# Corner products, first solution and last head scalings in another order, in a two-layer kernel on eight cores

## The chip, the cores and the metric

The kernel runs on the 8 cores of one Trainium2 chip. Each core takes one of 8 sequences of 256 tokens with 128 features, with all weights, and no core talks to another. The metric is the device time in microseconds of the slowest core.

## The reference, cut to what matters

The program is four sub-layers, each wrapped in two layer norms and a residual: `x = x + LN(f(LN(x)))`. The first is a gated delta rule (linear attention with a state), the second a small feed-forward layer, the third causal attention with 16 heads, the fourth a mixture of 8 experts. The change touches the first sub-layer and its seam to the second:

```
def step(Sst, inp):                      # one token, each of 16 heads of 64
    q_t, k_t, v_t, g_t, b_t = inp
    Sst = Sst * jnp.exp(g_t)[..., None, None]
    kv = jnp.einsum('bhkv,bhk->bhv', Sst, k_t)
    delta = (v_t - kv) * b_t[..., None]
    Sst = Sst + k_t[..., None] * delta[..., None, :]
    o = jnp.einsum('bhkv,bhk->bhv', Sst, q_t)
h_ = o * jax.nn.silu(z)
h_ = h_ * jax.lax.rsqrt(mean(h_ * h_) + EPS) * norm_weight
x = x + LN(h_ @ W_out.T)
x = x + LN(ffn(LN(x)))                   # relu(s * W1 + b1), 64 x 16 inner units
```

## The kernel before, in words

There is no scheduler. Each engine (TensorE, VectorE, ScalarE, GpSimd, SyncE) runs one written list of instructions in order, and the lists meet in semaphores. The 8 banks of PSUM are handed out by a helper, `banks.take`: a product is put into a bank named by `at=`, or else into the next one in turn, and TensorE waits in `begin` until the bank's last content has been read out (`used`). A `filled` semaphore tells the reader that a product is there.

**The delta rule in chunks.** The 256 tokens are 4 spans of 64, each of 2 chunks of 32. VectorE first solves a triangular system for all chunks (until L1367), which leaves the inverses of the 32x32 diagonal blocks. TensorE then makes the corner block that joins the two chunks of a span, in two products: `cross_in` (key products times the upper inverse, L499) and, from it, `cross_out` (L502). `corners(first=C, second=D)` issues the first of span C and the second of span D, alternating. Between the two, ScalarE empties `cross_in` (`keep_cross`, through `evacuate`, L961). ScalarE also spreads the 32x32 inverses into the 64x64 inverse `T64` (`spread_inverse`, L1076, two instructions a call), and VectorE adds the corner (`join`, L1386), which needs `cross_out` and the spread, and releases the semaphore `inverse` for that span.

**The first solution and the state.** `from_values(C)` multiplies the inverse of span C with its values (L515), `from_state(C)` adds the part that comes from the state, ScalarE moves the sum out of PSUM (`evacuate("u..")`, L961), `to_state(C)` makes the state's update (L515) and VectorE's `carry` adds it (L1400, L1403). `keys_on_state` and `queries_on_state` (L534) multiply the state; ScalarE's `keep_state` (L961) empties the first of them. So spans follow one another in a chain. `values_of(3, 2)` and `values_of(3, 3)` are the last two of four tap products for the values of span 3 (L426); `keep_v` (L1035) takes them through the activation. ScalarE's list goes on with a table load (L1089) and two scalings of `wout` (L1091, L1114).

**The seam.** For each span VectorE multiplies the output by the gate (`gate`, L1418 to L1425), ScalarE squares it (L1098), VectorE sums (`sum_squares`, L1429), ScalarE takes the root (`roots`, L1102, L1104) and VectorE scales the heads (`scale_heads`, L1433). TensorE transposes the result (`tail_turn`, L340), ScalarE empties it (`keep_turned`, L1108), and `tail_out` multiplies by `wout` (L609): spans 0 and 1 for the first 128 tokens (g=0), 2 and 3 for the other 128 (g=1). Then come a layer norm and the residual (L112, L114, L118, L120, L1444), the next layer norm (L125), its transpose (`ffn_norm`, L340), the first feed-forward product (`ffn_hidden`, L630), ScalarE's activation of it (`ffn`, L1146), and the second product (`ffn_out`, bias L638, then L642).

Of the kernel before, what the change touches and what calls it, by code (L numbers as in the profile page):

```python
# [7 lines left out]
ALU = mybir.AluOpType  # L8
# [7 lines left out]
WIDTH = 128  # L16
# [115 lines left out]
def sandwich(nc, ins, out):  # L132
    with ExitStack() as ctx:
# [18 lines left out]
        banks = Banks(nc, ctx)  # L152
# [170 lines left out]
        with nc.Block() as block:  # L323
            @block.tensor
            def _(pe):
# [3 lines left out]
                def begin(name, **how):  # L329

                    ps = banks.take(name, **how)
                    for sem_of, value in banks.free_at(name):
                        pe.wait_ge(sem_of, value)
                    return ps
# [148 lines left out]
                def corners(first=None, second=None):  # L483

                    if first is not None:
                        ps_in = begin(f"cross_in{first}", at=(5, 6, 0, 1)[first])
                    if second is not None:  # L490
                        ps_out = begin(f"cross_out{second}", at=(4, 2, 7, 3)[second])
                        pe.wait_ge(T_turned, 2)
                        pe.wait_ge(*banks.used_at(f"cross_in{second}"))
                    for x, (r, n) in enumerate((r, n) for r in range(REP) for n in range(KT)):
                        at = slice(x * CH, (x + 1) * CH)
                        for s in range(SIDES):
                            upper, lower = quad(2 * s), quad(2 * s + 1)
                            if first is not None:
                                last_in = nc.tensor.matmul(ps_in[lower, at], kk_cross[upper, lane(r, n, first), :],  # L499
                                                           T_rows[upper, lane(r, n, first), :], start=True, stop=True)  # L500
                            if second is not None:
                                last_out = nc.tensor.matmul(ps_out[upper, at], Z_cross[lower, second, at],  # L502
                                                            TT[lower, lane(r, n, second), :], start=True, stop=True)
                    if first is not None:
                        last_in.then_inc(banks.filled(f"cross_in{first}"), 1)
                    if second is not None:
                        last_out.then_inc(banks.filled(f"cross_out{second}"), 1)
# [11 lines left out]
                def from_values(C, at):  # L519


                    ps = begin(f"u{C}", at=at)
                    pe.wait_ge(inverse, C + 1)
                    pe.wait_ge(*banks.used_at(f"v{C}"))
                    last = of_spans(lambda s: ps[side(s), :], lambda s, n, r: T64[side(s), lane(r, n, C), :], V[:, C, :], last_of=(C == 0))
                    if C == 0:
                        last.then_inc(banks.filled(f"u{C}"), 1)
# [40 lines left out]
                corners(first=1)  # L568
                values_of(3, 2)
                corners(first=2, second=0)  # L570
                corners(first=3, second=1)
                values_of(3, 3)
                from_values(0, 5)
                corners(second=2)
                pe.wait_ge(*banks.used_at("keys0"))
                to_state(0)
# [21 lines left out]
                def tail_turn(g):  # L598
                    for C in (2 * g, 2 * g + 1):
                        pe.wait_ge(h_ready, C + 1)  # L600
                        transposed(f"hT{C}", Z[:, C, :], 4)

                def tail_out(g):
                    ps = begin(f"delta{g}")
                    pe.wait_ge(scaled, 2)
                    for C in (2 * g, 2 * g + 1):
                        pe.wait_ge(*banks.used_at(f"hT{C}"))
                    for n in range(VT):
                        last = nc.tensor.matmul(ps[:, 0:WIDTH], HT[:, n, g * PART:(g + 1) * PART], wout[:, n ^ 1, :],  # L609
                                                start=(n == 0), stop=(n == VT - 1))  # L610
                    last.then_inc(banks.filled(f"delta{g}"), 1)
# [12 lines left out]
                def ffn_hidden(g):  # L624
                    pe.wait_ge(*banks.used_at(f"fT{g}"))
                    for i in range(2):
                        ps = begin(f"hid{g}{i}")
                        for j in range(4):
                            c = (4 * i + j) * PART
                            last = nc.tensor.matmul(ps[:, j * PART:(j + 1) * PART], win_rep[:, c:c + PART], fxT[g][:],  # L630
                                                    start=True, stop=True)
                        last.then_inc(banks.filled(f"hid{g}{i}"), 1)
# [122 lines left out]
                    nc.tensor.matmul(ps[:, 0:WIDTH], gatesT[g][:], be_rows[:], start=True, stop=True  # L755
                                     ).then_inc(banks.filled(f"be{g}"), 1)

                tail_turn(1)
                ffn_norm(0)
                ffn_hidden(0)  # L760
                tail_out(1)
                ffn_out(0)
                ffn_norm(1)
# [189 lines left out]
            def _(act):  # L953
# [116 lines left out]
                def spread_inverse(first, last):  # L1070

                    act.wait_ge(T_turned, 2)
                    for b in (1, 0):
                        nc.scalar.activation(by_span(T64, first, last)[:, :, :, b * CH:(b + 1) * CH], by_span(TT, first, last),  # L1076
                                             ACT.Copy, scale=of_chunk[:, b:b + 1]).then_inc(halves, 1)

                keep_cross(0)
                keep_cross(1)  # L1080
                spread_inverse(0, 1)
                keep_cross(2)
                keep_cross(3)
                spread_inverse(1, 2)
                spread_inverse(2, SPANS)
                keep_v(2)
                evacuate("u0", U[:, 0, :])
                keep_v(3)
                act.preload_act_table_set("natural_log_exp_and_others")  # L1089
                act.wait_ge(in_out, 16)  # L1090
# [34 lines left out]
                keep_turned(1)  # L1125
                squares(2)
                squares(3)
                roots(2)
                roots(3)

                def tail_turn(g):
                    for C in (2 * g, 2 * g + 1):
# [56 lines left out]
                                         ).then_inc(banks.used(f"gT{g}"), 1)  # L1189

                norm_delta.run_root(act, 0)
                tail_turn(1)
                norm_f.run_root(act, 0)
                keep_norm("fT", 0)
                ffn(0, 0)
                ffn(0, 1)
                norm_delta.run_root(act, 1)
# [67 lines left out]
            def _(dve):  # L1265
# [185 lines left out]
                def add_shift(norm, g):  # L1451
# [4 lines left out]
                    else:  # L1456
# [19 lines left out]
                gate(2)  # L1476
                gate(3)
                sum_squares(2)
                dve.wait_ge(*banks.filled_at("ffn_bias"))
                nc.vector.tensor_tensor(out_bias[:], banks.tile("ffn_bias")[0:1, 0:WIDTH], bout_row[:], ALU.add  # L1480
                                        ).then_inc(banks.used("ffn_bias"), 1)
                dve.wait_ge(*banks.used_at("ffn_bias"))
                dve.sem_inc(bias_row)
                sum_squares(3)

                def norm_moments(norm, g, res, added):
                    dve.wait_ge(res, g + 1)
# [4 lines left out]
                    norm.run_output(dve, g, xn[:, g, :], x_res[:, g, :]).then_inc(normed, 1)  # L1492

                add_moments(norm_delta, 0, "delta0")
                scale_heads(2)
                add_output(norm_delta, 0, "delta0", res_delta)
                norm_moments(norm_f, 0, res_delta, norm_delta)
                scale_heads(3)
                norm_output(norm_f, 0, f_normed)

                dve.wait_ge(in_ffn, 16 * 6)
                nc.vector.tensor_tensor(ffn_shift[:], ffn_cols[:, 3, :], ffn_cols[:, 0, :], ALU.mult).then_inc(ffn_prep, 1)
# [235 lines left out]
```

## Time and profile before

| what | value |
|---|---|
| median of 3 timed runs | 170.17 us (169.99 to 170.24) |
| profiled execution's own time | 170.14 us |
| span of its slowest core, core 6 | 168.1 us |
| spans of cores 0 to 7 | 166.9, 166.9, 167.0, 166.9, 166.7, 166.7, 168.1, 167.5 us |
| mean granted TensorE clock, cores 0 to 7 | 0.931, 0.922, 0.932, 0.933, 0.919, 0.919, 0.923, 0.923 |
| core 6: TensorE matmul, weight load, VectorE, ScalarE, GpSimd busy | 126.0, 95.5, 99.2, 88.0, 43.6 us |

The time is the span of the slowest core and some 2.0 us around it. Times in the rows count from the first instruction of the core in question. Two stretches matter here: 50 to 64 us (corners and first solution) and 80 to 98 us (the seam).

### The profile page before, as it was taken

The page shows a single profiled execution, that of the slowest core. Times are in us where ns is not written, and L with a number is a line of the kernel's source. Part 1 is how long each engine was busy: PE and PEld are TensorE (multiplying, and loading weights), DVE is VectorE, ACT ScalarE, POOL GpSimd, SP SyncE. Part 2 cuts the span into 40 slices and gives each one's busy share as a digit, 9 for nine tenths or more (in the row PEclk, how much of TensorE's full clock was granted, in tenths as well). Part 3 has the DMA queues.
Part 4 walks back from the last instruction along what each step waited for, and adds up shares of the span by engine and source line. Part 5 has one row for each costly group of instructions (what it writes and reads, how often), then busy time and mean ns, then how long its engine had stood idle before and what let it go on. Part 6 is the DMA issues. An engine that isn't in the chain of part 4 may idle for free.

```text
span 168.1 us, 4313 instructions; the slowest of 8 cores (166.7 to 168.1 us)
## 1 busy us (share of the span) xinstructions
PE 126.0 (75%) x1714; PEld 95.5 (57%) x1714; DVE 99.2 (59%) x296; ACT 88.0 (52%) x267; POOL 43.6 (26%) x40
## 2 busy tenths in 40 slices
PE   0680683999919999999538968978998969996610
PEld 0460631533505689888417966947977958973200
DVE  3278698999999422457941161376355354616883
ACT  3355459996303785234742638189616968422201
POOL 7100549999930993700000000000000000000000
PEclk9998579999995799999995799999999999999985
DMA  4999999904600000000000000000000000000000
GB/s 93 150 323 266 327 298 292 297 16 142 236 0 4 4 4 4 0 4 4 0 0 4 0 0 2 4 2 0 4 0 0 0 4 2 0 0 0 0 20 16
DMA packets 5415, 10.59 MB, mean 63 GB/s; under 512 B 1098, under 2 KB 3732, under 8 KB 5268
## 3 DMA queue, kind: packets, MB, share of 16 engines
q1 hardware_dynamic: 5396, 10.32, 20.8%
q8 instruction: 14, 0.23, 0.5%
q14 instruction: 5, 0.04, 0.1%
HBM read 10.19 MB, written 0.13 MB: 61 GB/s over the span
## 4 chain that ended last, share of the span: by engine, by line
PE 38%; DVE 16%; POOL 12%; ACT 11%; issue 6%; DVEq 0%; POOLq 0%
PE psum L515 7%; PE psum L707 6%; POOL M_tiles L894 5%; POOL yk_yq L903 4%; PE psum L659 4%; ACT yk_yq L1166 3%; PE psum L725 2%; PE psum L642 2%; PE psum L534 2%; PE psum L630 2%; DVE mixed L1589 2%; PE psum L499 2%; DVE yk_yq L1527 2%; PE psum L683 2%; PE psum L694 1%
## 5 line engine op out<-in xcount | busy, mean ns | idle before, releaser
L426 PE MATMUL psum<-M_tiles,xnT_pad 128*64 128x512 f32 x64 | 16.8, 642 | 3.3 <-POOL M_tiles L894 3.3
L1166 ACT ACTIVATE yk_yq<-yk_yq,least 128x128 f32<-128x128 f32 (+1 forms) x32 | 14.2, 446 | 4.6 <-DVEq L1533 4.5
L1527 DVE CUSTOM_DVE_ANT_0 yk_yq<-psum,BK 128x128 f32<-128x128 f32 (+1 forms) x32 | 10.2, 355 | 5.0 <-PE psum L683 2.7
L1360 DVE TENSOR_TENSOR psum<-psum,D 128x31 f32<-128x31 f32 (+15 forms) x31 | 10.8, 349 | 1.1
L707 PE MATMUL psum<-D,T_tiles 128*128 128x64 f32 x96 | 11.2, 274 | 0.0
L1356 DVE TENSOR_TENSOR D<-D,psum 128x31 f32<-128x31 f32 (+15 forms) x31 | 10.5, 338 | 1.1
L707 PEld LDWEIGHTS psum<-D,T_tiles 128*128 128x128 f32 x96 | 11.0, 192 | 0.0
L426 PEld LDWEIGHTS psum<-M_tiles,xnT_pad 128*64 128x64 f32 x64 | 4.2, 144 | 9.6 <-issue 8.6
L894 POOL TENSOR_TENSOR M_tiles<-M_tiles,wqkv 128x1024 f32<-128x1024 f32 x4 | 9.3, 2377 | 0.3 <-POOLq L888 0.3
L515 PE MATMUL psum<-V,D 64*64 64x64 f32 x256 | 9.1, 220 | 0.0
L659 PE MATMUL psum<-xnT_pad,wqkv 128*128 128x128 f32 x64 | 8.2, 280 | 1.2 <-ACT xnT_pad L961 1.2
L961 ACT ACTIVATE M_tiles<-psum 128x512 f32<-128x512 f32 x7 | 4.0, 591 | 9.4 <-PE psum L534 5.7
L515 PEld LDWEIGHTS psum<-V,D 64*64 64x64 f32 x256 | 8.2, 135 | 1.2 <-issue 1.0
L694 PE MATMUL psum<-ident,yk_yq 128*128 128x128 f32 x48 | 7.0, 276 | 2.0 <-ACT yk_yq L1166 2.0
L392 PE MATMUL psum<-yk_yq 64*32 64x64 f32 x128 | 3.9, 310 | 6.2 <-ACT yk_yq L1000 6.2
L659 PEld LDWEIGHTS psum<-xnT_pad,wqkv 128*128 128x128 f32 x64 | 7.5, 192 | 1.7 <-ACT xnT_pad L961 1.5
L683 PE MATMUL psum<-D 64*128 64x128 f32 x96 | 7.0, 285 | 1.0 <-DVE D L1508 1.0
L1175 ACT ACTIVATE T_tiles<-psum 128x256 f32<-128x256 f32 (+1 forms) x16 | 7.2, 477 | 0.5 <-PE psum L694 0.5
L1508 DVE COPY D<-psum 128x512 f32<-128x512 f32 x6 | 4.1, 690 | 5.6 <-PE psum L659 5.3
L683 PEld LDWEIGHTS psum<-D 64*128 64x128 f32 x96 | 5.8, 187 | 2.7 <-DVE D L1508 1.3
L694 PEld LDWEIGHTS psum<-ident,yk_yq 128*128 128x128 f32 x48 | 5.4, 143 | 3.3 <-issue 3.2
L1146 ACT ACTIVATE T_tiles<-psum,ffn_shift,ffn_cols 128x128 f32<-128x128 f32 x16 | 6.0, 462 | 2.4 <-PE psum L630 2.4
(225 smaller groups left out, 304.2 us busy)
## 6 DMA issues: line engine op xcount, KB each, us to landing
M_tiles<-in_v_taps SPq DMA_DIRECT2D x1, 2048.0 KB, 12.6
BK<-in_distance_rows SPq DMA_DIRECT2D x1, 2048.0 KB, 21.2
wqkv<-in_wv SPq DMA_DIRECT2D x1, 512.0 KB, 7.0
wz<-in_wz SPq DMA_DIRECT2D x1, 512.0 KB, 14.0
win_rep<-in_win_rep SPq DMA_DIRECT2D x1, 512.0 KB
w_out<-in_wout_rep SPq DMA_DIRECT2D x1, 512.0 KB
wout<-in_wout SPq DMA_DIRECT2D x1, 512.0 KB, 16.5
BK<-in_wp SPq DMA_DIRECT2D x1, 512.0 KB, 15.2
```

Source lines behind the costliest of these rows:

```text
L426: last = nc.tensor.matmul(banks.tile(f"v{C}")[side(s), :], xnT_pad[:, C * SP + tap:(C + 1) * SP + tap], by_half(wv_taps[:, tap, :], s), st ...
L515: last = nc.tensor.matmul(ps(s)[:, own(n, r)], weights(s, n, r), right[side(s), own(n, r)], start=first and (n, r) == OWN_ORDER[0], stop=l ...
L659: last = nc.tensor.matmul(ps[:, j * PART:(j + 1) * PART], w[:, c:c + PART], axT[g][:], start=True, stop=True)
L683: last = nc.tensor.matmul(banks.tile(f"s{g}{i}")[:, c:c + PART], qT[g][at, tile, :], kT[b][at, tile, :], start=True, stop=True)
L694: last = nc.tensor.transpose(ps[:, e * TOKENS + b * PART:e * TOKENS + (b + 1) * PART], probs[j % AHEAD][:, e, c], ident[:])
L707: last = nc.tensor.matmul(ps[:, head(n)], PT[:, m, b * PART:(b + 1) * PART], AV[b][:].rearrange("p j n -> p (j n)")[:, head(m)], start=(b ...
L894: nc.gpsimd.tensor_tensor(wv_taps[:, tap, :], wv_taps[:, tap, :], wqkv[:, 2 * KEYS:], ALU.mult).then_inc(v_scaled, 1)
L1166: last = nc.scalar.activation(piece, piece, ACT.Exp, scale=-1.0, bias=least[j % AHEAD][:, e:e + 1], accum_out=sums[g][:, pair(j).start + 2 ...
L1175: nc.scalar.activation(PT[:, pair(j), cols], banks.tile(f"P{g}{j}")[:] .rearrange("p (e n) -> p e n", e=2)[:, :, cols], ACT.Copy).then_inc ...
L1356: nc.vector.tensor_tensor(part, B_ch[:, r, r + 1:CH].unsqueeze(1).to_broadcast(size), T_ch[:, 0:r + 1, r].unsqueeze(2).to_broadcast(size), ...
L1360: nc.vector.tensor_tensor(below, below, part, ALU.subtract).then_inc(T_steps, 1)
L1527: last = nc.vector.tensor_tensor_reduce(probs[j % AHEAD][:, e, 0:cols], banks.tile(name)[:, e * TOKENS:e * TOKENS + cols], bias[:, pair(j) ...
```

## The change

It does five things. (1) `cross_out` of spans 2 and 3 go to banks 6 and 1 instead of 7 and 3. (2) TensorE's `from_values(0)` moves ahead of the last pair of corner calls and of `values_of(3, 3)`. (3) ScalarE spreads span 1's inverse before it empties `cross_in` 2 and 3, and then moves span 0's solution out before it spreads spans 2 and 3 and takes the values of span 2. (4) At the seam TensorE transposes spans 2 and 3 (`tail_turn(1)`) after the first feed-forward product of g=0 instead of before its norm's transpose, and ScalarE empties these transposes after the norm's. (5) ScalarE's roots of spans 2 and 3, VectorE's sum and scalings for them, and the row `out_bias`, move behind steps of the g=0 norms.

```
-                        ps_out = begin(f"cross_out{second}", at=(4, 2, 7, 3)[second])
+                        ps_out = begin(f"cross_out{second}", at=(4, 2, 6, 1)[second])
...
                 corners(first=2, second=0)
+                from_values(0, 5)
                 corners(first=3, second=1)
                 values_of(3, 3)
-                from_values(0, 5)
                 corners(second=2)
...
-                tail_turn(1)
                 ffn_norm(0)
                 ffn_hidden(0)
+                tail_turn(1)
                 tail_out(1)
...
                 keep_cross(0)
                 keep_cross(1)
                 spread_inverse(0, 1)
+                spread_inverse(1, 2)
                 keep_cross(2)
                 keep_cross(3)
-                spread_inverse(1, 2)
+                evacuate("u0", U[:, 0, :])
                 spread_inverse(2, SPANS)
                 keep_v(2)
-                evacuate("u0", U[:, 0, :])
                 keep_v(3)
...
                 squares(2)
                 squares(3)
-                roots(2)
-                roots(3)
...
                 norm_delta.run_root(act, 0)
-                tail_turn(1)
+                roots(2)
+                roots(3)
                 norm_f.run_root(act, 0)
                 keep_norm("fT", 0)
+                tail_turn(1)
                 ffn(0, 0)
...
                 sum_squares(2)
-                (out_bias: wait, add, release)
-                sum_squares(3)
                 add_moments(norm_delta, 0, "delta0")
-                scale_heads(2)
+                sum_squares(3)
                 add_output(norm_delta, 0, "delta0", res_delta)
                 norm_moments(norm_f, 0, res_delta, norm_delta)
-                scale_heads(3)
+                scale_heads(2)
                 norm_output(norm_f, 0, f_normed)
+                scale_heads(3)
+                (out_bias: wait, add, release)
```

## Rows read from the trace of the kernel before

**Rows 1.** The profile page, its first line.

```profile
span 168.1 us, 4313 instructions; the slowest of 8 cores (166.7 to 168.1 us)
```

**Rows 2.** Chain of waits, core 6, 48 to 100: start, length, engine, tile, line.

```profile
52.40 1.91 PE psum L426 x4
...
56.26 0.38 ACT chunk_tiles L961
56.65 2.02 ACT D L1076 x4
58.66 0.49 ACT V L1035
...
59.89 2.01 PE psum L515 x64
...
64.12 1.84 PE psum L515 x62
...
82.92 0.70 DVE ssq L1429
...
84.71 0.36 DVE x_res L1444
...
85.81 0.61 DVE Z L1433
...
87.16 0.60 ACT HT L1108
...
88.28 0.36 DVE xn L125
...
89.52 3.78 PE psum L630 x16
...
96.09 2.00 PE psum L642 x16
```

**Rows 3.** Timeline of TensorE, core 6: start, length, instructions, idle before.

```profile
56.15 1.41 PE L426 MATMUL psum<-M_tiles,xnT_pad 128*64 128x512 f32 x4
...
59.20 0.69 PE L502 MATMUL psum<-D,chunk_tiles 32*32 32x32 f32 x32 [0.56 <-ACT V L1035]
...
81.05 2.02 PE L609 MATMUL psum<-wout,HT 128*128 128x128 f32 x16 [0.83 <-ACT HT L1108]
```

**Rows 4.** The same of core 7.

```profile
51.49 1.08 PE L426 MATMUL psum<-M_tiles,xnT_pad 128*64 128x512 f32 x4
...
56.10 1.02 PE L426 MATMUL psum<-M_tiles,xnT_pad 128*64 128x512 f32 x2 [1.14 <-issue]
...
58.99 1.15 PE L515 MATMUL psum<-V,T_tiles 64*64 64x64 f32 x32 [0.17 <-ACT V L961]
```

**Rows 5.** Timeline of VectorE, core 6: the first join.

```profile
55.58 0.48 DVE L1386 SCALAR_TENSOR_TENSOR D<-psum,of_chunk,D 128x256 f32<-128x256 f32 x1
```

**Rows 6.** Timeline of ScalarE, core 6.

```profile
60.13 1.28 ACT L1089 ACT_TABLE_LOAD   x1
61.43 1.06 ACT L1091 ACTIVATE wout<-wout 128x1024 f32<-128x1024 f32 x1
63.04 0.60 ACT L961 ACTIVATE M_tiles<-psum 128x512 f32<-128x512 f32 x1 [0.55 <-PE psum L534]
...
91.69 1.50 ACT L1146 ACTIVATE T_tiles<-psum,ffn_shift,ffn_cols 128x128 f32<-128x128 f32 x4 [2.23 <-PE psum L630]
```

**Rows 7.** Busy time by stretch: core 6 (twice), core 7, core 4.

```profile
core 6: us, PE busy (x) PEld busy (x) DVE busy (x) ACT busy (x) POOL busy (x), PEclk, DMA share, GB/s
50.10:56.80 6.70, 6.31 (x198) 4.26 (x200) 5.77 (x5) 2.48 (x7) 2.32 (x2) 0.50 0.01 2
87.60:94.30 6.70, 5.25 (x23) 4.96 (x24) 0.59 (x3) 3.22 (x11) 0.00 (x0) 0.50 0.01 2
...
50.10:56.00 5.90, 4.60 (x198) 2.81 (x199) 5.68 (x5) 4.07 (x10) 1.61 (x1) 1.00 0.01 3
...
85.10:91.80 6.70, 4.22 (x17) 3.53 (x18) 1.09 (x4) 1.75 (x7) 0.00 (x0) 0.50 0.01 2
```

More of the change, by code:

```diff
@@ L490, in corners @@
                     if second is not None:
-                        ps_out = begin(f"cross_out{second}", at=(4, 2, 7, 3)[second])
+                        ps_out = begin(f"cross_out{second}", at=(4, 2, 6, 1)[second])
                         pe.wait_ge(T_turned, 2)
@@ L570, in _ @@
                 corners(first=2, second=0)
+                from_values(0, 5)
                 corners(first=3, second=1)
                 values_of(3, 3)
-                from_values(0, 5)
                 corners(second=2)
@@ L756, in moe_shift @@
                                      ).then_inc(banks.filled(f"be{g}"), 1)
-                tail_turn(1)
                 ffn_norm(0)
                 ffn_hidden(0)
+                tail_turn(1)
                 tail_out(1)
@@ L1081, in _ @@
                 spread_inverse(0, 1)
+                spread_inverse(1, 2)
                 keep_cross(2)
                 keep_cross(3)
-                spread_inverse(1, 2)
+                evacuate("u0", U[:, 0, :])
                 spread_inverse(2, SPANS)
                 keep_v(2)
-                evacuate("u0", U[:, 0, :])
                 keep_v(3)
@@ L1127, in _ @@
                 squares(3)
-                roots(2)
-                roots(3)
                 def tail_turn(g):
@@ L1191, in _ @@
                 norm_delta.run_root(act, 0)
-                tail_turn(1)
+                roots(2)
+                roots(3)
                 norm_f.run_root(act, 0)
                 keep_norm("fT", 0)
+                tail_turn(1)
                 ffn(0, 0)
@@ L1478, in _ @@
                 sum_squares(2)
[L1479 to L1484, printed above, removed]
                 def norm_moments(norm, g, res, added):
@@ L1494, in _ @@
                 add_moments(norm_delta, 0, "delta0")
-                scale_heads(2)
+                sum_squares(3)
                 add_output(norm_delta, 0, "delta0", res_delta)
                 norm_moments(norm_f, 0, res_delta, norm_delta)
+                scale_heads(2)
+                norm_output(norm_f, 0, f_normed)
                 scale_heads(3)
-                norm_output(norm_f, 0, f_normed)
+                dve.wait_ge(*banks.filled_at("ffn_bias"))
+                nc.vector.tensor_tensor(out_bias[:], banks.tile("ffn_bias")[0:1, 0:WIDTH], bout_row[:], ALU.add
+                                        ).then_inc(banks.used("ffn_bias"), 1)
+                dve.wait_ge(*banks.used_at("ffn_bias"))
+                dve.sem_inc(bias_row)
                 dve.wait_ge(in_ffn, 16 * 6)
```

## The prediction

> **What bounds the kernel now.** I read the spans of the cores first. Core 6 sets the time: its span is 168.1 us, the others' are 166.7 to 167.5 [rows 1], and the profiled execution took 170.14 us, so some 2.0 us lie around the span. The median of the timed runs is 170.17, so I take the profiled execution as a usual one.
>
> Then the chain of waits of core 6 over the two stretches [rows 2]. In the first, 50 to 64, TensorE carries nearly all of it. Its one stall is on ScalarE: the third `cross_in` is emptied (56.26), four spreading instructions follow (56.65, 2.02 us), then the values of span 2 leave bank 7 (58.66), and only then can the `cross_out` of span 2 start at 59.20 in that bank, after 0.56 us of idle TensorE [rows 3]. `to_state(0)` begins at 59.82 within the piece of 59.89, and the first `from_state` at 64.1. From there to 79 TensorE is the bound with holes of 0.3 us, so what is late at 64 is late at 79.
>
> In the second stretch, 80 to 98, the chain goes from engine to engine: last sum of squares (82.92), residual (84.71), scaling of span 3's heads (85.81), emptying of its transpose (87.16), then only the root and output of the next norm (88.28), and the first feed-forward product of g=0 (89.52, 3.78 us). The norm's own work waits in ScalarE's and TensorE's lists behind that of spans 2 and 3. The second feed-forward product ends at 98.09.
>
> Last the granted clock of both stretches [rows 7]. On core 6 it was 0.50 (1.2 GHz) from 50.1 to 56.8, after TensorE had stood idle for VectorE's solve. On core 7 it was 1.00 (2.4 GHz) over the same stretch. From 87.6 to 94.3 core 6 had 0.50, core 4 from 85.1 to 91.8. Its price: one `values_of` takes 1.91 us on core 6 [rows 2] and 1.08 on core 7 [rows 4].
>
> **Part 1, corners and first solution: no gain on TensorE, a loss behind it.** `from_values(0)` now stands before the last pair of corner calls. It waits for the first join, which VectorE ran from 55.58 to 56.06 on core 6 [rows 5] directly behind its own list, not behind TensorE; no reordering makes it earlier. The two pairs of corner calls of before ran from 54.31 to 56.15 [rows 2, 3], 0.92 each. So TensorE is through the first pair at 55.2 and now idles to 56.15, 0.95 us, where it had the second pair. On core 7 it gets there about 53.2 and idles nearly 3 us; before it worked there until 55.0 and then idled 1.14 us with nothing waited for ("issue") [rows 4], which this hole swallows.
>
> From 56.15 on, at full clock: first solution 1.1 (the same form takes 1.15 with its tail [rows 4]), pair of corners 0.9 as an upper bound, `values_of(3, 3)` 1.0, `cross_out` of span 2 0.6 (0.69 with its tail [rows 3]). That is 59.75: `to_state(0)` starts at 59.8, as before on core 6. The 0.56 us that the freed bank 7 gives back has been paid with 0.95 us of hole less 0.4 us of `values_of` that is now past the slow clock. On core 7 it is 59.5 to 59.8 against 58.99 [rows 4], 0.5 to 0.8 later.
>
> ScalarE comes next. It now waits for the `cross_in` of span 3 (about 58.3), and behind that wait stand the first solution's emptying, the spread of spans 2 and 3 (two instructions, 1.3 us), two activations of values (0.5 each, [rows 2]), the table load 1.28 and the first `wout` scaling 1.06 [rows 6]. 58.35 + 0.3 + 0.5 + 1.3 + 1.0 + 1.28 + 1.06 = 63.8. The state product that it must then empty (63.04 before, after 0.55 us idle [rows 6]) is emptied from 63.8 to 64.4, and `from_state(1)` starts at 64.5. The join of span 2, which needs that spread (60.5), ends near 61.0, and bank 6, now its bank, is what `from_values(1)` wants at 60.9: 0.1 to 0.3 us, within the same 64.5. So without any change of the clock the first stretch costs core 6 0.4 us (64.1 to 64.5), core 7 0.9, and all cores meet at 64.1 to 64.5, where only core 6 was before.
>
> The clock makes it more. The hole sits where TensorE had just begun to work again after the solve. On cores that were at 1.00 here I expect it to fall, on cores at 0.50 to stay there some 3 us longer. The cold price: `values_of` +0.9 [rows 2, 4], and up to as much for the first solution, for which no row at 0.50 exists: between 1.1 and 2.2, and I take 1.8, by the ratio of `values_of` in those rows. With both cold until about 59: 56.15 + 1.8 + 0.9 + 1.1 + 0.6 = 60.6 for `to_state(0)`; 4.25 us later (59.85 to 64.1 before) `from_state(1)`, at 64.9. That is +0.8 on the slowest core, my value. The ends are 0.0 (core 7's path with a warm clock, 64.1) and +2.0 (clock low to 62).
>
> The Trainium skill ("TensorE: Matmul & The Clock Gate", Part 1: The HAM clock gate) says that the slow clock is the default state and activity releases it. Rows 7 agree as far as they go: 0.50 after the solve's idle time. By that rule the hole costs, by its absence the stretch would cost only the 0.4 us.
>
> **Part 2, the seam: a gain, partly handed back.** The product by `wout` ends at 83.07 [rows 3]. Its moments no longer wait for the last sum (until 83.62): 0.45 us, so the residual starts at 84.26 instead of 84.71 [rows 2]. The moments of the next norm follow (0.36 + 0.15 + 0.5), at 85.3 its root (0.5, two ScalarE instructions), the output 0.36: it ends at 86.3 instead of 88.64, 2.3 us earlier, since the scalings, transposes and emptyings of spans 2 and 3 are out of its way. The first feed-forward product starts at 87.0 instead of 89.5.
>
> But ScalarE's activations of it, 8 at 0.375 (four take 1.50 [rows 6]), which ran beside that product before, now stand behind the emptying of two transposes that TensorE makes only after the whole product. With the slow clock over all of it: 87.1 + 3.7 (product) + 2.0 (two transposes of 4, 1.1 warm) + 0.65 (emptying, 0.60 in [rows 2]) + 2.0 (`tail_out`, 2.02 [rows 3]) + 0.4 (bias) + 2.0 (96.09 [rows 2]) = 97.85, against 98.09: -0.25; the 8 activations (93.4 to 96.4) just fit beside it. If the clock comes back half way, as it may since the work there is denser than before, the product takes 2.9, the transposes 1.1: 96.3 to 96.9, a gain of 1.2 to 1.7. I take -0.35 for the core that ends last: cores meet this seam at the clock of cores 4 and 6 [rows 7], and the worst placed of eight decides. `out_bias`, `roots` and the scalings of spans 2 and 3 are hidden: ready before 88, wanted after 90. The bank changes of the seam are free (banks 4 to 7 are read out by 82).
>
> **The sum.** 170.14 + 0.8 - 0.35 = 170.6 us.
>
> **The rivals.**
> (a) Faster. The clock is not hurt by the hole and returns earlier in the seam: +0.4 on core 6 and -1.2, -0.8 in all, 169.4. For it: core 7 held 1.00 through 1.14 us of idle time [rows 4], and the norm's output really is 2.3 us earlier. Against: core 7's hole becomes nearly 3 us. It decides from the point at which activity in the seam starts before 87.5.
> (b) The two cancel: the first stretch +0.8 to +1.1, the seam -1.0, 170.2 within 0.3. For it: a core that comes late to the seam gets the clock back sooner in its work.
> (c) The clock stays low to 62 or falls a second time: +2.0 and -0.6, 171.5. For it: 6.7 us at 0.50 on core 6 although TensorE was busy for 6.31 of them [rows 7].
>
> **Chances.** Forecast 0.40, its own range 170.3 to 171.0; (a) 0.28; (b) 0.21; (c) 0.11. What a measurement tells from no change is 0.2%, 0.34 us. The forecast is slower by more than that in nine of ten, (c) always, (a) nearly always faster, (b) same in three of four with the rest split evenly: faster 0.30, same 0.22, slower 0.48. The range of 8 in 10 runs from the middle of (a), 169.2, to (c), 171.6.
>
> **What would show it.** Right: an idle piece of TensorE before the first solution (L515), ended by the join (L1386) at 56.1; ScalarE busy without gap from 58.3 to the state product's emptying, at 63.8 or later; `from_state(1)` at 64.5 to 65.2 on the slowest core; more of 50 to 60 at 0.50; f's norm output at about 86.3 plus that shift, its first activation (L1146) not before 91. Wrong: a first solution that starts before 55.5, a granted clock of 1.00 on all cores from 56 on, or activations that start beside the feed-forward product.

## The result

The changed kernel takes 181.37 us (median of four runs, 180.59 to 182.17) against 170.20 (169.99 to 170.24) for the kernel before on the same chip: ratio 1.0671, 95% interval 1.0617 to 1.0725. The prediction, 170.6 with a range of 169.2 to 171.6, was wrong. Ratios and their intervals, here and below, leave out executions in which one half of the chip ran slower than the other or that lay well above their kernel's fastest, so a ratio need not be the quotient of the two medians. The first things to read are the page's span, its row of the granted clock and its costliest groups. This is the page of the changed kernel: busy us, share of the span and number of instructions of each engine; the granted clock in 40 equal slices, in tenths; and one group of instructions with its count, its busy us, the mean ns of one and the idle time before.

```profile
span 178.6 us, 4313 instructions; the slowest of 8 cores (169.4 to 178.6 us)
...
PE 139.0 (78%) x1714; PEld 105.9 (59%) x1714; DVE 99.4 (56%) x296; ACT 88.2 (49%) x267; POOL 42.7 (24%) x40
...
PEclk9999696999975599999969999999999755556965
...
L707 PE MATMUL psum<-D,T_tiles 128*128 128x64 f32 x96 | 17.6, 368 | 0.0
```

The kernel executes as many instructions as before. Its new low stretch of the clock is at the right: slices 32 to 36, about 140 to 164 us, where the diff changes nothing. There stand the value products of the attention sub-layer (L707) for the second 128 tokens (g=1), and over the whole kernel one L707 takes 368 ns where it took 274. The page of before has this line:

```profile
L707 PE MATMUL psum<-D,T_tiles 128*128 128x64 f32 x96 | 11.2, 274 | 0.0
```

One core of the eight, core 3, has a span of 169.4 us; the other seven have 176.5 to 178.6.

The busy time by stretch of the changed kernel: core 2 (twice), core 4 (twice), core 3 (columns as in [rows 7]):

```profile
core 2: us, PE busy (x) PEld busy (x) DVE busy (x) ACT busy (x) POOL busy (x), PEclk, DMA share, GB/s
51.70:61.80 10.10, 8.33 (x200) 4.86 (x196) 4.57 (x5) 5.02 (x12) 6.96 (x5) 0.50 0.01 3
140.50:164.20 23.70, 23.70 (x103) 21.71 (x103) 5.24 (x23) 6.78 (x19) 0.00 (x0) 0.50 0.00 0
...
85.20:91.90 6.70, 5.21 (x23) 4.91 (x24) 2.20 (x8) 0.83 (x4) 0.00 (x0) 0.50 0.01 2
139.90:160.10 20.20, 20.20 (x93) 19.24 (x94) 3.75 (x17) 5.70 (x16) 0.00 (x0) 0.50 0.00 0
...
139.90:160.10 20.20, 17.58 (x120) 13.55 (x118) 10.66 (x45) 8.36 (x27) 0.00 (x0) 1.00 0.00 0
```

Over the same 20.2 us core 4 (0.50) did 93 products without any gap, core 3 (1.00) did 120 and had 2.6 us idle. The granted clock is what these rows show to differ between the two cores. The chain of waits of core 2, the one that ended last:

```profile
54.36 1.77 issue
56.13 1.97 PE psum L515 x32
...
59.10 1.91 PE psum L426 x4
...
62.01 2.01 PE psum L515 x64
...
66.24 1.84 PE psum L515 x62
...
89.18 3.67 PE psum L630 x16
...
96.99 2.00 PE psum L642 x16
...
140.33 6.79 PE psum L707 x32
...
149.25 6.72 PE psum L707 x32
...
158.66 3.73 PE psum L725 x16
```

Two things are to be seen. The first `from_state` starts at 66.24 where it started at 64.12 [rows 2]: 2.1 us lost in the stretch that the diff touches, slowest core against slowest core. And from 140 on the same products take twice what they took: 6.79 us for 32 of L707. Here is the timeline of TensorE on core 6 of the kernel before, at that place:

```profile
138.33 0.63 PE L694 MATMUL psum<-ident,yk_yq 128*128 128x128 f32 x4 [1.38 <-ACT yk_yq L1166]
...
139.32 3.76 PE L707 MATMUL psum<-D,T_tiles 128*128 128x64 f32 x32
...
144.25 3.68 PE L707 MATMUL psum<-D,T_tiles 128*128 128x64 f32 x32
```

And the timeline of TensorE of the changed kernel: core 4 at the seam and at this place, then core 3:

```profile
86.33 0.48 PE L340 MATMUL psum<-ident,xn 128*128 128x128 f32 x1 [3.29 <-DVE xn L125]
87.17 3.78 PE L630 MATMUL psum<-xnT_pad,win_rep 128*128 128x128 f32 x16 [0.37 <-ACT xnT_pad L961]
...
95.53 2.05 PE L642 MATMUL psum<-w_out,T_tiles 128*128 128x128 f32 x16
...
137.82 0.63 PE L694 MATMUL psum<-ident,yk_yq 128*128 128x128 f32 x4 [1.38 <-ACT yk_yq L1164]
...
138.81 6.19 PE L707 MATMUL psum<-D,T_tiles 128*128 128x64 f32 x32
...
139.63 0.63 PE L694 MATMUL psum<-ident,yk_yq 128*128 128x128 f32 x4 [1.38 <-ACT yk_yq L1164]
```

The hole ahead of the transposes of L694 is 1.38 us on all three, before and after, on the core whose clock falls (core 4, at 139.8) and on the one whose clock doesn't (core 3). So the length of the hole does not tell them apart, nor do the products around it. The question for the experiments was what does.

### The profile page after: what moved, and what is told of

It reads as the page before. It is cut to its first block, busy times and chain, and to the rows that moved or that the text cites. A ratio compares the mean times of both kernels' runs of the same rounds, so it can differ in the third digit from the quotient of the medians.

```text
span 178.6 us, 4313 instructions; the slowest of 8 cores (169.4 to 178.6 us)
## 1 busy us (share of the span) xinstructions
PE 139.0 (78%) x1714; PEld 105.9 (59%) x1714; DVE 99.4 (56%) x296; ACT 88.2 (49%) x267; POOL 42.7 (24%) x40
## 4 chain that ended last, share of the span: by engine, by line
PE 60%; DVE 18%; ACT 11%; issue 6%; DMA 1%; POOL 1%; DVEq 0%; ACTq 0%; POOLq 0%
PE psum L426 10%; PE psum L707 10%; PE psum L515 8%; PE psum L659 3%; ACT yk_yq L1164 3%; PE psum L725 3%; DVE yk_yq L1292 3%; PE psum L609 2%; PE psum L642 2%; PE psum L534 2%; PE psum L340 2%; PE psum L630 2%; DVE mixed L1589 2%; PE psum L694 2%; DVE yk_yq L1527 2%
## 5 line engine op out<-in xcount | busy, mean ns | idle before, releaser
L426 PE MATMUL psum<-M_tiles,xnT_pad 128*64 128x512 f32 x64 | 18.9, 710 | 3.2 <-POOL M_tiles L894 3.2
L707 PE MATMUL psum<-D,T_tiles 128*128 128x64 f32 x96 | 17.6, 368 | 0.0
L707 PEld LDWEIGHTS psum<-D,T_tiles 128*128 128x128 f32 x96 | 17.4, 284 | 0.0
L1527 DVE CUSTOM_DVE_ANT_0 yk_yq<-psum,BK 128x128 f32<-128x128 f32 (+1 forms) x32 | 10.2, 355 | 5.0 <-PE psum L683 2.7
L515 PE MATMUL psum<-V,D 64*64 64x64 f32 x256 | 9.9, 231 | 1.8 <-issue 1.8
L515 PEld LDWEIGHTS psum<-V,D 64*64 64x64 f32 x256 | 9.0, 145 | 2.0 <-issue 1.9
L694 PE MATMUL psum<-ident,yk_yq 128*128 128x128 f32 x48 | 7.9, 301 | 2.0 <-ACT yk_yq L1164 2.0
L694 PEld LDWEIGHTS psum<-ident,yk_yq 128*128 128x128 f32 x48 | 6.3, 159 | 3.3 <-issue 3.2
L1042 ACT ACTIVATE T_tiles<-psum,tail 128x64 f32<-128x64 f32 x32 | 6.7, 425 | 2.1 <-PE psum L441 2.1
L392 PE MATMUL psum<-yk_yq 64*32 64x64 f32 x128 | 3.4, 283 | 5.4 <-ACT yk_yq L1000 5.4
L1542 DVE TENSOR_TENSOR M_tiles<-psum,recip 128x512 f32<-128x512 f32 x4 | 2.8, 692 | 8.5 <-PE psum L707 8.5
## 6 DMA issues: line engine op xcount, KB each, us to landing
wz<-in_wz SPq DMA_DIRECT2D x1, 512.0 KB, 13.8
BK<-in_wp SPq DMA_DIRECT2D x1, 512.0 KB, 13.8
```

The costliest lines, as they stand in the source:

```text
L426: last = nc.tensor.matmul(banks.tile(f"v{C}")[side(s), :], xnT_pad[:, C * SP + tap:(C + 1) * SP + tap], by_half(wv_taps[:, tap, :], s), st ...
L515: last = nc.tensor.matmul(ps(s)[:, own(n, r)], weights(s, n, r), right[side(s), own(n, r)], start=first and (n, r) == OWN_ORDER[0], stop=l ...
L694: last = nc.tensor.transpose(ps[:, e * TOKENS + b * PART:e * TOKENS + (b + 1) * PART], probs[j % AHEAD][:, e, c], ident[:])
L707: last = nc.tensor.matmul(ps[:, head(n)], PT[:, m, b * PART:(b + 1) * PART], AV[b][:].rearrange("p j n -> p (j n)")[:, head(m)], start=(b ...
L1527: last = nc.vector.tensor_tensor_reduce(probs[j % AHEAD][:, e, 0:cols], banks.tile(name)[:, e * TOKENS:e * TOKENS + cols], bias[:, pair(j) ...
```

## Theory and rivals

The theory is that whether a hole brings a fall depends on where it lies relative to the clock's earlier changes. As a measure I take, for each core, the time from the clock's last rise (the end of its low stretch in the seam, 89 to 97 us) to the first L707 product of g=1, called the distance. Before it was 44.72 to 46.05 us on the eight cores, and none fell. In the changed kernel core 3 had 46.06 and did not fall; the others had 46.43, 46.44, 46.57, 46.73, 46.76, 46.84 and 47.61, and all fell. The change lengthens it in the seam: on core 4 the clock rises at 91.9 before and at 92.0 after, but the second feed-forward product, 2.05 us long both times, starts at 94.63 before and 95.53 after, so more is left to do behind the rise. TensorE of core 4 of the kernel before, timeline:

```profile
94.63 2.05 PE L642 MATMUL psum<-w_out,T_tiles 128*128 128x128 f32 x16
```

The rivals: (r1) one part of the change does harm by itself (its order of banks or lists), wherever the clock stands; (r2) the late fall follows from the time that was lost earlier, by mere lateness; (r3) it is chance, and comes with the chip or the run.

## Experiments

**Each half alone.** `p1_corners` has the banks, TensorE's order and ScalarE's order of the first stretch, without the seam. `p2_seam` has only the seam.

```diff
 # p1_corners: the hunks at 488, 568 and 1079 alone
+at=(4, 2, 6, 1)[second]            # corners
+from_values(0, 5)                  # ahead of corners(first=3, second=1)
+spread_inverse(1, 2)               # ahead of keep_cross(2)
+evacuate("u0", U[:, 0, :])         # ahead of spread_inverse(2, SPANS)
 # p2_seam: the other hunks alone
```

> Parts 1 to 3 of the change alone (banks, first solution, spreads), the seam as before. Theory A (the late fall of the clock at 140 us comes from where the hole before the value products of g=1 lies after the last rise near 93 us, and only the seam part moves that): no late fall, time from the last rise to those value products 44.7 to 46.1 us on every core as before, 50 to 64 us later by 0.8 to 1.3, so 171.0 to 171.6 us. Rival B (the hole in front of the first solution is what ends in the long fall, by more load or a later rise): late fall here too, 179 to 182 us.

> Parts 4 and 5 alone (transposes of spans 2 and 3 behind the first feed-forward product, roots, sums and scalings moved), corners and first solution as before. Theory A: the last rise now comes at an earlier place of the work, the value products of g=1 start 46.4 us or more after it on most cores, the clock falls there and stays at 0.50 for about 20 us: 178.5 to 181 us. Rival B: no late fall, and the seam gains 0.3 to 1: 169.2 to 170.0 us.

Measured: `p1_corners` 181.87 us (173.41 to 182.08), its six single runs at 173.41, 174.26 and four at 181.8 to 182.1; `p2_seam` 178.07 (177.83 to 178.50). For `p1_corners` the expectation, 171.0 to 171.6 without a late fall, failed. Its profiled execution was the one of 173.41, itself above that range and without a late fall; its distances are 45.78 to 46.04, just short of where falls were seen. In the four long ones one to three cores took 178.3 to 180.1 us at a mean granted clock of 0.84 to 0.86, the others 167.0 to 171.1. None of the four was traced, so that these cores had the same late fall is likely, not shown. `p2_seam` came out a little under its range of 178.5 to 181. On `p2_seam` seven cores fell (46.45 to 47.20, and 47.53), core 4 at 47.92 did not; its span is 165.6 us beside 174.4 to 175.8 of the six others that stayed low some 20 us. The busy time by stretch of `p2_seam`, core 1 and core 4:

```profile
138.70:159.00 20.30, 20.30 (x94) 19.34 (x94) 4.13 (x17) 6.08 (x17) 0.00 (x0) 0.50 0.00 0
...
138.70:153.70 15.00, 13.27 (x97) 10.82 (x96) 6.54 (x26) 6.13 (x19) 0.00 (x0) 1.00 0.00 0
```

So the seam alone brings the fall, and the first stretch alone probably does in some executions, though they share no edit: this speaks against r1. `p2_seam` is not late anywhere (its seven cores reach L707 at 136.9 to 138.0, those of the kernel before at 137.9 to 139.3) and falls: against r2.

**Only the distance.** `before_delay` is the kernel before with three VectorE products of 128x512 that nobody reads, ahead of an unchanged step at 109 us, long after the rise and long before the hole.

```diff
                 add_output(norm_fo, 1, "ffn1", res_ffn)
+                for n in range(3):
+                    nc.vector.tensor_tensor(V[:, n, :], SQ[n], SQ[n], ALU.mult)
```

> The kernel before with three extra VectorE products of 128x512 (about 0.6 us each) ahead of the first score's finishing, at 109 us: nothing else is changed. Theory A: the distance from the last rise to the value products of g=1 grows by 1.8 us, from 44.7 to 46.1 to 46.5 to 47.9, into the range in which seven cores of the changed kernel fell, so the clock falls near 141 us on most cores: 179 to 182 us. If the distance doesn't matter: 171.9 to 172.1 us.

Measured: 182.20 us (180.26 to 182.38), ratio 1.0649 (1.0565 to 1.0732), just above the 179 to 182 of the theory and far from the 172 of its rival. Nothing of the change is in it, so r1 can't explain this fall. Its busy time by stretch, core 1 (distance 47.26) and core 2 (48.95):

```profile
142.90:163.10 20.20, 20.20 (x93) 19.25 (x93) 4.17 (x17) 6.12 (x17) 0.00 (x0) 0.50 0.00 0
...
142.90:163.10 20.20, 17.66 (x120) 13.63 (x118) 10.59 (x44) 8.36 (x27) 0.00 (x0) 1.00 0.00 0
```

Five cores with 47.13 to 47.40 fell (spans 177.5 to 180.1), three with 48.95, 48.95 and 49.18 did not (171.3 to 172.9). These three had the same delay and came later still: lateness does not bring it, the place does.

**A longer shift.** `p2_delay` is `p2_seam` with the same three products.

> The seam of the change and the three extra VectorE products (1.8 us) at 109 us. With the seam alone six cores had the value products of g=1 at 46.4 to 47.6 us after the last rise and fell there; a core at 47.9 didn't. Position theory: with 1.8 us more they lie at 48.3 to 49.4, past the stretch in which falls were seen, and most cores don't fall: 170.8 to 171.6 us, faster than the 178 of the seam alone though it does more; a core that now comes into the bad stretch from below may still give single runs of 179. If a long time since the rise is what counts: 179.5 to 181 in every run.

Measured: 180.61 (180.28 to 181.49): the expectation of about 171 failed. The distances came out at 49.43 to 50.47, longer than I had aimed for. Core 7 at 49.43 held its clock, the seven from 49.57 on fell. Busy time by stretch, core 0 and core 7:

```profile
140.80:161.10 20.30, 20.30 (x94) 19.34 (x94) 4.17 (x17) 5.96 (x17) 0.00 (x0) 0.50 0.00 0
...
140.80:161.10 20.30, 16.93 (x116) 13.18 (x115) 10.72 (x46) 8.20 (x26) 0.00 (x0) 1.00 0.00 0
```

All profiled cores whose hole was left as it is:

| kernel | distances without a fall | distances with a fall |
|---|---|---|
| before | 44.72 to 46.05 (8 cores) | none |
| changed | 46.06 (1) | 46.43 to 47.61 (7) |
| p1_corners | 45.78 to 46.04 (8) | none |
| p2_seam | 47.92 (1) | 46.45 to 47.53 (7) |
| before_delay | 48.95 to 49.18 (3) | 47.13 to 47.40 (5) |
| p2_delay | 49.43 (1) | 49.57 to 50.47 (7) |

The 48 cores sort without an exception, but by stretches, not by a threshold, and the stretches were read off these same cores: the second one, from 49.57 on, was not expected. The traces show what joins them. On the 19 cores that fell in the changed kernel, `p2_seam` and `before_delay` the fall itself comes 47.8 us behind the rise, and on the seven of `p2_delay` 51.2 us behind it. At that moment the L707 products of a falling core had been running for 0.2 to 1.6 us. Those of the 22 spared cores had been running for 1.7 us or more at both moments, or had not yet begun at 47.8. So the falls go with what TensorE was doing at one of two moments, counted from the rise.

That disposes of r3 as the cause of a given core's fall. What differs from one execution to the next is where the rise lies. The kernel before sits within half a microsecond of the first stretch of falls; in the comparisons with the kernels below it gave single runs of 178.6 to 181.2 us (12 of 60). In each of them one core, once two, took 176.7 to 179.2 us and the others 166.4 to 168.8. No trace of one exists, so that they are this same fall is likely, not shown.

**The hole filled.** In `after_fill`, `before_fill`, `p1_fill` and `p2_fill` TensorE does three products without use in the late hole; the values they leave are overwritten, the computation is unchanged. The three take 2.74 us in the traces, not the 1.3 us that was expected of them, and so reach over the end of the hole.

```diff
 # in turn(g, j), behind begin(...), ahead of pe.wait_ge(exped, ...)
+                    if (g, j) == (1, 5):
+                        for _ in range(3):
+                            nc.tensor.matmul(ps[:], wp[:, 0:PART], wp[:, 0:BANK], start=True, stop=True)
```

> The changed kernel with three extra TensorE products of 128x512 (1.3 us in all at full clock, results overwritten) in the hole before the sixth transposes of g=1, ahead of the wait for their exponentials. Theory A: TensorE is no longer idle there, so no core's clock falls at 140 us, L707 takes 0.28 us as before, and what is left is the first stretch and the seam: 170.8 to 172.3 us. Rival C (a limit on sustained load, which more matmuls make worse): the fall stays or comes earlier, 180 us or more.

> Control: the kernel before with the three extra TensorE products of after_fill in the same late hole. Theory A: no core of the kernel before fell there in its profiled run, so the filler has nothing to save and costs at most its own overhang: 170.0 to 170.7 us. If the filler shortens something else as well, it comes out under 169.5 and the reading of after_fill is in doubt.

> Corners and first solution of the change (parts 1 to 3) with the late filler: the price of the first stretch alone, without a late fall. By the run of these parts alone whose slowest core was 171.2 with no late fall: 172.0 to 173.8 us, 50 to 66 with more time at 0.50 than before (up to 13.7 us on one core). If the first stretch cost only the 0.4 us of the warm count: 170.6.

> The seam of the change (parts 4 and 5) with the late filler: the gain of the seam alone. Cores with the last rise early in the first feed-forward product gain 1.2 to 1.7, the worst placed 0.3: 168.9 to 169.9 us. If the seam gained nothing: 170.2.

| kernel | median, us | ratio to before | 95% |
|---|---|---|---|
| before_fill | 170.56 | 1.0007 | 0.9978 to 1.0035 |
| p2_fill | 169.76 | 0.9955 | 0.9919 to 0.9991 |
| p1_fill | 173.49 | 1.0174 | 1.0127 to 1.0221 |
| after_fill | 172.15 | 1.0134 | 1.0072 to 1.0196 |

All four met their expectations. The busy time by stretch of `after_fill`, core 3:

```profile
52.10:65.50 13.40, 11.33 (x266) 8.48 (x264) 5.42 (x6) 7.50 (x13) 8.73 (x7) 0.50 0.02 4
139.90:160.10 20.20, 18.51 (x127) 14.61 (x126) 9.67 (x43) 9.46 (x30) 0.00 (x0) 1.00 0.00 1
```

No core of the four traces fell at 140, although six cores of `after_fill` (46.65 to 47.43) and others of the two halves had distances at which all had fallen. (L707 starts 3.1 us behind the first filler product and 2.4 behind the start of the hole without it; even counted from the hole's start, two cores of `after_fill` and three of `p2_fill` lie where every unfilled one fell.) Of the 67 timed executions of the kernels with the late filler five were long all the same, but with other cores long together (all four of one half of the chip in three of them, two in the two of `best2`); none was traced, so what made them long stays open. The filler costs the kernel before nothing that can be told (+0.07%, within its interval), so the late fall is worth 181.37 - 172.15 = 9.2 of the 11.2 us. The rest is the two parts: 173.49 - 170.56 = +2.9 for the first stretch, 169.76 - 170.56 = -0.8 for the seam, 2.1 together, where `after_fill` says 2.3 by its ratio.

**What in the first stretch costs 2.9.** All three kernels here have the late filler. `p1_banks` has the banks and ScalarE's order only, `p1_order` TensorE's order only, `p1_hole` all of part 1 with one filler product in the new hole.

```diff
 # p1_hole, in from_values, ahead of pe.wait_ge(inverse, C + 1)
+                    if C == 0:
+                        pe.wait_ge(in_ffn, 16 * 6)
+                        nc.tensor.matmul(ps[:], win_rep[:, 0:PART], win_rep[:, 0:BANK], start=True, stop=True)
```

> Banks and ScalarE's order of the change, TensorE's order as before, with the late filler of three. Theory A1: TensorE keeps its work before the first solution, the clock does as in the kernel before; the solution's emptying comes before the spreads, and the wait for bank 7 is gone: 170.0 to 170.8 us, with no more time at 0.50 in 50 to 60 than before. Rival: 171.5 us or more.

> Only TensorE's order of part 2 (the first solution ahead of the last pair of corner calls and of the last tap product), banks and ScalarE's order as before, with the late filler of three. Theory A1 (the hole that this order opens in front of the first solution is what the first stretch loses, by the clock): nearly the whole loss of the three parts together, 172.5 to 174 us, one core or more at 0.50 until 60 or 65. Rival (ScalarE's order and the banks are what costs): 170.3 to 171.

> All three parts of the first stretch and one extra TensorE product of 128x512 (0.9 us at full clock, 1.7 at half, overwritten) in the hole before the first solution, with the late filler of three. If the loss is the clock's: less time at 0.50 after 56 on most cores, 171.0 to 172.3 us against 173.5 without it. If it is the wait for the join itself: 173.5 us or more.

Measured: `p1_banks` 171.02 (ratio 1.0051, 1.0027 to 1.0075), just above its range, so the banks and ScalarE's order cost something by themselves, for a reason that was not looked for; six of its cores have 0.50 for 6.8 us or more of 49 to 58, more than expected. `p1_order` 174.84 (1.0250, 1.0221 to 1.0280), above its range and more than all of part 1; `p1_hole` 172.30 (1.0099, 1.0072 to 1.0125), at the upper end of its range. TensorE's timeline of `p1_order`, core 5:

```profile
60.88 0.76 PE L502 MATMUL psum<-D,chunk_tiles 32*32 32x32 f32 x32 [1.95 <-ACT V L1038]
```

Without the freed banks the moved solution leaves 1.95 us of idle TensorE for bank 7, and the clock falls a second time at 61 to 63 on all eight cores. So the banks and the order belong together, as far as they go. Busy time by stretch of `p1_hole`, core 5:

```profile
51.90:55.30 3.40, 3.40 (x70) 1.45 (x66) 3.22 (x3) 2.17 (x6) 0.92 (x1) 0.50 0.03 5
56.00:66.00 10.00, 9.69 (x327) 8.26 (x329) 2.77 (x5) 6.72 (x11) 8.47 (x8) 1.00 0.01 3
```

and TensorE's timeline and busy time of `p1_fill`, core 5, the same without that one product:

```profile
56.12 1.97 PE L515 MATMUL psum<-V,D 64*64 64x64 f32 x32 [2.18 <-issue]
```

```profile
52.20:65.60 13.40, 11.22 (x264) 8.61 (x264) 5.38 (x6) 7.39 (x13) 8.84 (x7) 0.50 0.01 4
```

One product in the hole and the clock is back at 55.3 instead of 65.7 on this core, with 327 products in 10 us instead of 264 in 13.4. Where the slow clock begins differs from one execution to the next, so one core of each is a weak comparison; the mean time at 0.50 before 70 us over the eight cores is 8.5 us in `p1_fill`, 4.7 in `p1_hole` and 3.0 in the kernel before. The product brings the kernel 1.2 us of the 2.9. Core 5's span is then 167.8 us, 0.3 to 1.1 above the usual cores of before [rows 1]: what is left on a core that has no more slow clock than those. What is left of the kernel's 1.7 us sits on cores like 3 (span 170.3), which still has 0.50 from 55.9 to 59.3 and then from 86.6 to 96.8 in the seam, 10.2 us where before had 6.8.

**A kernel that beats both.** The hole in the seam (3.29 us) is a place where nobody wants TensorE. `best1` is the kernel before with the seam of the change and fillers in three holes (4 ahead of the corners, 5 in the seam, 3 late), `best2` the same with 3, 3 and 2, `best3` with none ahead of the corners, 3 in the seam and 2 late.

```diff
+                filler("fill_seam", 3)     # 3 products of 128x512 by win_rep, read by nobody
                 ffn_norm(0)
```

> The kernel before with the seam of the change and three fillers of 128x512 products whose results are overwritten: four (1.7 us) before the first corners, five (2.1 us) before the transpose of the first feed-forward norm, three in the late hole. Theory A: the granted clock stays at 1.00 from 50 to 150 on all cores; values_of and corners at 1.08 and 0.75 us, the first feed-forward product in 2.0 instead of 3.8: spans of 164 to 165.5, 166 to 167.5 us. If the fillers cost their own time in front of what follows them, or the clock falls all the same: 169 to 171 us.

> Corners as before, seam of the change, and fillers cut to the holes by what one of them took in best1 (0.86 us): three before the first corners, three before the transpose of the first feed-forward norm, two in the late hole. The clock stays at 1.00 from 50 to 150 and the fillers no longer delay what follows: spans 163.5 to 165.5, 166 to 167.5 us. If the fillers' cost and not their length was the matter in best1: 169 us or more.

> Seam of the change, three fillers before the transpose of the first feed-forward norm, two in the late hole, none before the corners. Theory: the first stretch is as in the kernel before (slowest core at most 1.0 late), the seam 3 us shorter: spans 164 to 165.3, 166.3 to 167.5 us. If it isn't the first stretch that held best2 up: 169 us again.

Measured: `best1` 170.11 (0.9974, 0.9929 to 1.0019), a miss: one such product takes 0.86 us (two records of 0.43), twice what I had taken, so the five in the seam took 4.46 us on core 0 and overhung their hole of 3.29. `best2` 169.60 (0.9943, 0.9922 to 0.9964), a miss again. All its cores stop within the corner products with nothing waited for, for 0.3 to 2.1 us, and on cores 1, 2 and 4 the clock falls at 57.2 to 57.7. TensorE's timeline of `best2`, core 1, whose clock fell, and core 0, whose clock did not:

```profile
55.98 0.21 PE L506 MATMUL psum<-D,T_tiles 32*32 32x32 f32 x1 [2.06 <-issue]
...
56.24 0.21 PE L506 MATMUL psum<-D,T_tiles 32*32 32x32 f32 x1 [1.88 <-issue]
```

`best3`: 167.24 us (167.16 to 167.89), ratio 0.9816 (0.9785 to 0.9847), within what was expected and 1.8% faster than the kernel before. Its page, first line, then TensorE's timeline and the busy time by stretch of core 0:

```profile
span 165.3 us, 4332 instructions; the slowest of 8 cores (163.9 to 165.3 us)
```

```profile
82.80 2.74 PE L341 MATMUL psum<-win_rep 128*128 128x512 f32 x6
86.26 0.33 PE L347 MATMUL psum<-ident,xn 128*128 128x128 f32 x1 [0.73 <-DVE xn L125]
86.96 2.05 PE L637 MATMUL psum<-xnT_pad,win_rep 128*128 128x128 f32 x16 [0.37 <-ACT xnT_pad L972]
...
93.08 2.05 PE L649 MATMUL psum<-w_out,T_tiles 128*128 128x128 f32 x16
```

```profile
87.60:94.30 6.70, 5.87 (x50) 5.42 (x48) 0.82 (x3) 4.34 (x12) 0.00 (x0) 1.00 0.01 2
```

The stretch 87.6 to 94.3 that stood at 0.50 on core 6 [rows 7] is at 1.00, and the first feed-forward product takes 2.05 us instead of 3.78 [rows 2]. The second ends at 95.13 instead of 98.09, and nothing falls at 140. None of its six executions was long. What the fillers would bring without the seam's new order was not tried.

## Why the prediction was wrong, point by point

**The step that failed is the sum itself.** It added the two stretches that the diff touches to the profiled time, and so took everything behind 98 us as a mere shift, at a price of nothing. No rival touched it either. It holds 9.2 of the 11.2 us. What stood in its place: a hole of 1.38 us that the kernel before has too, and whose effect on the clock depends on where it lies from the clock's last rise. Its place in the trace, an idle TensorE at 136.95 to 138.33 followed by 64 narrow products, was there to be priced: 32 of L707 take 3.76 us at 1.00, and the 6.79 that they took at 0.50 is in the ratio of the two rows of `values_of` that the prediction had (1.08 and 1.91).

**Part 1: the mechanism right, the size wrong.** The hole ahead of the first solution is there and ends with the join: 56.13 on core 2, 56.15 predicted. VectorE's timeline of core 2, the join:

```profile
55.49 0.48 DVE L1386 SCALAR_TENSOR_TENSOR D<-psum,of_chunk,D 128x256 f32<-128x256 f32 x1
```

The clock did there what was expected of it on five cores: it fell at 56.0 to 56.3 on cores 0, 5 and 6, which had 1.00, and stayed at 0.50 until 61.9 and 60.4 on cores 2 and 3. On cores 1, 4 and 7 it rose at 54.4 to 54.9 and held through the hole. The term mis-sized is how long the clock stays low: "until about 59" was taken, it was 61.9 on core 2 and 65.7 on the worst core of `p1_fill`. So `values_of(3, 3)` took 1.91 us [rows 2, the same form cold] where 1.1 stood in the sum, the first solution 1.97 where I took 1.8 between 1.1 and 2.2, and `to_state(0)` started at 62.0, not 60.6. The 4.25 us from there to `from_state(1)` came out at 4.23. So core 2 lost 2.1 us where the value was 0.8 and the upper end 2.0; on the core at 0.50 until 65.7 those 4.25 us grow too, and the whole part measured 2.9. Rival (c), "the clock stays low to 62", was nearest to what the slowest core did, at a chance of 0.11. Even without the late fall the time, 172.15, would have lain above the range.

**ScalarE's list: right, and not what decided.** ScalarE of core 2 of the changed kernel, timeline:

```profile
59.16 0.38 ACT L961 ACTIVATE chunk_tiles<-psum 128x256 f32<-128x256 f32 x1 [4.36 <-PE psum L499]
...
59.91 1.33 ACT L1076 ACTIVATE D<-D,of_chunk 128x512 f32<-128x512 f32 x2
...
62.24 1.28 ACT L1089 ACT_TABLE_LOAD   x1
63.53 1.06 ACT L1091 ACTIVATE wout<-wout 128x1024 f32<-128x1024 f32 x1
65.15 0.60 ACT L961 ACTIVATE M_tiles<-psum 128x512 f32<-128x512 f32 x1 [0.56 <-PE psum L534]
```

It is busy without a gap from 59.16 to 64.6 (58.35 to 63.8 predicted, later by what TensorE lost), but before the state's emptying it waits 0.56 us for TensorE again, as before [rows 6]: the slow products, not the list, end last.

**Part 2: the sum right where the clock stays low, the gain elsewhere.** Predicted -0.35, measured -0.8. The sum was for the slow clock over the whole first feed-forward product, and core 4 of the changed kernel had that. The norm's output ends at 86.3, as predicted; the first feed-forward product starts at 87.17 and takes 3.78 us at 0.50; the activations start at 92.9, not before 91 as predicted. The second product ends at 97.58 (97.85 predicted, from a product by `wout` that ends at the same 83.0). From the end of that product to the end of the second feed-forward product core 4 took 14.55 us, and in the kernel before 14.43: such a core gains nothing by this order. Over all eight cores the way took 14.4 to 15.2 us before. In `p2_fill` the low stretch is only 3.4 us on seven cores, and they took 13.5 to 13.8; the eighth, with 6.8 us, took 14.8. So most of the gain came from the clock's earlier return, to which the prediction gave 1.2 to 1.7 us but not its value. What the working did not ask is what this order does to the work left behind the clock's rise, which moves everything that depends on it.

**The clock's rule.** The prediction used the Trainium skill ("TensorE: Matmul & The Clock Gate", Part 1: The HAM clock gate), that the slow clock is the default and activity releases it. For the first stretch the traces agree: one more product in the hole gave the clock back. For the late one they show more: 20.20 us with TensorE busy for all 20.20 of them, at 0.50 throughout, on core 4. Busy in the sense of the profile was not enough here.

## What to carry to other kernels

Price every hole of TensorE at both levels of its clock, also behind the change: when an edit moves work relative to the clock's changes, a hole that cost nothing may cost the doubling of all that follows it. Compare the cores with each other first, since one that was spared (here core 3, 169.4 us) shows what is lost and where. And where a hole can't be closed, one or two products that nobody reads, sized by their own row in a trace and not by a guess (five of 0.86 us in a hole of 3.3 gave the gain back), may be worth more than the reordering: `best3` is 1.8% faster than before, the reordering of the seam with the late hole filled 0.45%.

## What was not expected of the hardware

A fall after a hole of only 1.38 us, kept for some 20.5 us of unbroken L707 products, transposes and L725 (all that core 4 did from 139.8 to 160.2). What ends it is open: on most cores it ended with the products of L725 or just behind them, on core 5 of `p2_seam` already at 147.4, after 10.2 us, within L707. Why the clock fell only at 47.8 or 51.2 us behind its last rise, and what exactly TensorE must have left undone by then, no run here explains. With them go the stretches of the distance (none to 46.06, falls from 46.43 to 47.61, none from 47.92 to 49.43, falls from 49.57).

TensorE also stops within long runs of small products with nothing waited for: 2.06 us in `best2`, 1.14 in the kernel before [rows 4]. What makes it stop is open. Nor does the length of the stop alone say whether the clock falls: in `best2` it fell after stops of 2.06, 1.65 and 1.25 us and held after 1.88 and 1.61. The three cores whose clock fell have spans of 167.1 to 167.6 us, four of the others 163.9 to 165.8, so these falls are the likely reason why the fillers ahead of the corners bring nothing; no run removed them to show it.
